# A two-layer graph kernel: the last three score pairs summed by node blocks, and the fourth pair's copies moved at the change of layers

### Which function is being tuned?

```python
def layer0(cur, m):
    head = (m > 0); head = head / sqrt(sum(head * head))
    inc = m + head
    return (inc @ cur) / sum(inc)
def layer1(x, adj):
    attn_a = sigmoid(concat([adj @ x, x]) @ Wa.T + ba)   # attn_b alike
    h = x @ W_sa
    scores = (h @ a_left)[:, None] + (h @ a_right)[None, :]
    e = where(adj != 0, exp(-leaky_relu(scores, 0.01)), 0)
    x_a = e / (sum(e) + 1e-5) @ h
    x_b = adj @ (x @ W_gcnb) + b_gcnb
    return sigmoid(attn_a * x_a + attn_b * x_b)
x = layernorm(x + layer0(x, adj))
x = layernorm(x + layer1(x, adj))
```

### What does the change do?

On ScalarE and VectorE, `cols_hi(3)` and `cols_lo(3)` are moved ahead of `turned_x1_hi(L)` and `turned_x1_lo(L)`, and `exp_hi(0)` comes behind `turned_x1_hi(L)` (as `exp_lo(0)` behind `turned_x1_lo(L)`). At the end, three pairs instead of two are summed block by block; the projections of blocks 12 and 13 come before them, those of 14 and 15 before the last pair of the first block instead of behind it. VectorE no longer issues `combine(i + 1)` between a block's residual sum and its moments, but block after block.

```diff
+    TAIL = 3
...
             x1_to_hi(L - 1)
             h_to_hi(L - 1)
+            cols_hi(3)
+            turned_x1_hi(L)
             exp_hi(0)
-            turned_x1_hi(L)
             relus(2)
             exp_hi(1)
             exps(2)
             h_to_hi(L)
-            cols_hi(3)
             x1_to_hi(L)
...
-                    dve.wait_ge(e_used, NP - 1 + b % GB)
+                    dve.wait_ge(e_used, NP - TAIL + 1 + b % GB)
...
             h_rest(L - 1)
             normed(L)
+            cols_lo(3)
+            turned_x1_lo(L)
             exp_lo(0)
-            turned_x1_lo(L)
             exp_lo(1)
             mask(2)
             h_rest(L)
-            cols_lo(3)
...
-            combine(NG - 1)
             for i in range(NG - 1, n):
-                sigmoid_sum(i)
-                if i + 1 < n:
-                    combine(i + 1)
-                moments(i)
+                combine(i)
                 if i > NG - 1:
                     finish(i - 1)
+                sigmoid_sum(i)
+                moments(i)
             finish(n - 1)
...
-            for m in range(NP - 2):
+            for m in range(NP - TAIL):
...
-            exp_ready(NP - 2)
-            exp_ready(NP - 1)
+            project_g(NB - GB)
+            project_g(NB - GB + 1)
             for r in range(GB):
-                for m in (NP - 2, NP - 1):
+                for m in range(NP - TAIL, NP):
+                    if r == 0:
+                        exp_ready(m)
+                    if r == 0 and m == NP - 1:
+                        project_g(NB - GB + 2)
+                        project_g(NB - GB + 3)
                     for j in range(2):
                         last = exp_blocks(m, j, r)
                 last.then_inc(e_used, 1)
-                if r == 0:
-                    project_g(NB - 2)
-                    project_g(NB - 1)
```

### Where does the old version spend its time?

How to read it: one execution, slowest core, us unless ns; L and a number is a source line. 1 busy time by engine, 2 the same in 40 slices (tenths; PEclk the granted TensorE clock), 3 DMA queues, 4 the chain that set the end, 5 groups by cost and what they waited for, 6 DMA issues and landing times.

```text
span 368.6 us, 6697 instructions
## 1 busy us (share of the span) xinstructions
PE 348.6 (95%) x2508; PEld 328.5 (89%) x2508; DVE 279.3 (76%) x529; ACT 267.8 (73%) x417; POOL 74.9 (20%) x115
## 2 busy tenths in 40 slices
PE   6699999999999999996999999999999999999990
PEld 6699899999999999974989998999998999899990
DVE  3887888888888888879466648986559884589536
ACT  2288888788888885969587676888578886588421
POOL 2325533333344333321000000300003000020003
PEclk9699999999999999998999999999999999999996
DMA  6934333323333331521313220443111723111001
GB/s 224 367 138 149 116 104 132 116 116 114 116 116 114 118 113 49 200 96 57 115 58 116 66 107 0 153 133 114 59 59 58 229 64 109 57 57 59 0 2 57
DMA packets 11779, 38.97 MB, mean 106 GB/s; under 512 B 994, under 2 KB 5092, under 8 KB 9828
## 3 DMA queue, kind: packets, MB, share of 16 engines
q1 hardware_dynamic: 11748, 38.55, 29.9%
HBM read 36.45 MB, written 2.10 MB: 105 GB/s over the span
## 4 chain that ended last, share of the span: by engine, by line
PE 82%; DVE 7%; DMA 3%; ACT 3%; issue 2%; POOL 2%; POOLq 0%; SPq 0%; DVEq 0%; ACTq 0%
PE e_acc L758 15%; PE e_acc L759 15%; PE e_acc L760 15%; PE agg L758 8%; PE agg L760 7%; PE agg L759 7%; PE e_acc L753 7%; DMA rows<-adj 3%; PE g_out L758 2%; PE g_out L760 2%; PE g_out L759 2%; PE g_out L764 1%; ACT pos L310 1%; POOL sl_rows L276 1%; DVE ct_lo L607 1%
## 5 line engine op out<-in xcount | busy, mean ns | idle before, releaser
L758 PE MATMUL e_acc<-x_hi,blk_hi 128*128 128x256 f32 x256 | 76.3, 298 | 0.3 <-DVE x_lo L508 0.3
L758 PE MATMUL e_acc<-h_hi,e_hi 128*128 128x258 f32 x256 | 72.8, 284 | 0.0
L759 PE MATMUL e_acc<-h_lo,e_hi 128*128 128x258 f32 x256 | 72.6, 284 | 0.0
L760 PE MATMUL e_acc<-h_hi,e_lo 128*128 128x258 f32 x256 | 72.4, 283 | 0.0
L760 PE MATMUL e_acc<-x_hi,blk_lo 128*128 128x256 f32 x256 | 72.3, 282 | 0.0
L759 PE MATMUL e_acc<-x_lo,blk_hi 128*128 128x256 f32 x256 | 72.2, 282 | 0.0
L617 DVE TENSOR_TENSOR e_lo<-e,e_hi 128x1024 fp32r<-128x1024 f32 x32 | 39.1, 1223 | 36.6 <-ACT e_hi L400 36.4
L299 ACT CAST blk_hi<-e_acc 128x512 fp32r<-128x512 f32 x64 | 36.9, 581 | 27.0 <-PE e_acc L753 25.7
L758 PE MATMUL agg<-ct_hi,x_hi 128*128 128x512 f32 x128 | 51.6, 403 | 3.5 <-DVE ct_lo L607 3.5
L480 DVE TENSOR_TENSOR blk_lo<-e_acc,blk_hi 128x512 fp32r<-128x512 f32 x64 | 43.6, 683 | 14.6 <-ACT blk_hi L299 14.5
L760 PE MATMUL agg<-ct_hi,x_lo 128*128 128x512 f32 x128 | 51.2, 400 | 0.0
(11 more groups left out here) (103 smaller groups left out, 680.7 us busy)
## 6 DMA issues: line engine op xcount, KB each, us to landing
c<-adj_t SPq DMA_DIRECT2D x32, 512.0 KB, 3.3
rows<-adj SPq DMA_DIRECT2D x15, 1024.0 KB, 4.8
x<-x SPq DMA_DIRECT2D x4, 512.0 KB, 6.8
out<-z SPq DMA_DIRECT2D x3, 512.0 KB, 3.4
rows<-adj SPq DMA_DIRECT2D x2, 512.0 KB, 4.7
w_f<-w_cat SPq DMA_DIRECT2D x1, 518.0 KB, 6.0
out<-z SPq DMA_DIRECT2D x4, 128.0 KB, 1.7
a_bc<-a_sa SPq DMA_DIRECT2D x1, 256.0 KB, 6.1
```

What stands on the lines that cost most here:

```text
L758: nc.tensor.matmul(dst, hi, mv_hi, start=start, stop=False)
L759: nc.tensor.matmul(dst, hi, mv_lo, start=False, stop=False)
L760: return nc.tensor.matmul(dst, lo, mv_hi, start=False, stop=stop)
```

### What were the times without the change?

| what | value |
|---|---|
| median of three runs | 370.62 us |
| profiled execution, its time / its span | 370.78 us / 368.6 us |
| busy TensorE matmul, VectorE, ScalarE, GpSimd | 95%, 76%, 73%, 20% |
| mean granted clock of TensorE | 0.979 |
| distance of starts of e_acc or g_out matmuls (258 columns) | 0.12 us |
| distance of starts of agg matmuls (512 columns), full clock | 0.235 us |
| `cols_hi`, `exp_hi`, `exps` on ScalarE; `cols_lo`, `exp_lo`, `mask` on VectorE | 1.04, 1.05, 1.06; 1.22, 1.23, 1.22 us |
| end: start of a block's first combine step to its z step / to its tanh / to its residual sum | 0.58 / 1.10 / 1.55 us |
| end: residual sum to stats, stats to aggregate, aggregate to the last scaling | 0.45, 0.46, 1.20 us |
| end: starts of the first combine steps of the four blocks | 356.25, 358.14, 360.03, 362.19 us |
| end: logits of blocks 12 and 13 to the first g_out matmul of block 14 | 352.54 to 353.80 us |

### What happened to the run time?

The kernel now needs 1.2% less time.

The changed kernel took 366.47 us (median of four runs, 366.33 to 366.58) against 370.81 us of the kernel before in the same comparison: ratio 0.9878, 95% interval 0.9861 to 0.9896. The profiled execution took 366.58 us with a span of 364.4 us, 4.2 us under the span before.

A forecast was written before the change was run, and what follows sets the result against it. TensorE was taken to bound the kernel up to its last matmul, VectorE's chain behind that. Terms 5.3 - 0.2 + 0.5 = 5.6 us sooner gave 365.0 us, range 364.1 to 366.8 us.

The forecast's parts named there:

- 5.3 us gained at the change of layers: Layer change: fourth sum starts at 166.91 us, first score pair through at 172.6 instead of 177.94 us, 5.3 us sooner.
- 0.2 us given back there: Layer change: the amount subtracted in the sum for later score copies, within a stated 0 to 0.5 us.
- 0.5 us gained at the end: Kernel's end: first combine at 354.2 instead of 356.25 us, but longer blocks; end at 366.0 against 366.5 us.
- the 1.94 us in which it waits for the turned x1: Layer change: ScalarE was to write the fourth pair's hi copy within this 1.94 us wait.
- The clock's share: Layer change: about 1.6 us of the 5.3 us gain comes from TensorE's clock, about 3.7 us from the wait.
- The step that failed: Layer change: first score copies come some 3.3 us later and push those behind them, giving back 0 to 0.5 us.
- the fifth pair's lo copy: After the layer change: forecast at about 172.6 us, just when TensorE asks for it.
- The end: Last blocks: first combine at 354.2 instead of 356.25 us, 2.56 instead of 1.98 us a block, 0.5 us sooner.
- The wait of about 0.6 us for the gates of blocks 12 and 13: Kernel's end: TensorE waits about 0.6 us, as these blocks' logits come behind the last lo scores.
- 14 and 6 matmuls of 0.12 us: Kernel's end: after the next projections at 351.55 us, these matmuls let the first combine start at 354.2 us.
- The way to the other side: Fifth and sixth pair: TensorE stalls, clock falls, 5.3 us lost; longer end blocks cost 1.5 us: 372.1 us; slower 0.02.

### Why was the prediction right, and which term was too small?

The prediction was 365.0 us with a range of 364.1 to 366.8 us. The kernel took 366.47 us: faster, as forecast, inside the range, but 1.5 us above the likeliest case. It summed 5.3 us gained at the change of layers, 0.2 us given back there, and 0.5 us gained at the end: 5.6 us. The traces show 5.3, 1.8 and 0.6 us: 4.1 us.

**The main cause.** The time fell because TensorE no longer stands still for 3.54 us behind the last projection of layer 0 and no longer runs at half clock afterwards. Before, the fourth pair's copies stood last in the hand-made orders of ScalarE and VectorE. With their move alone the kernel took 367.11 us against 370.63 us. In the traces the first score pair is through at 172.49 us instead of 177.94 us: 5.3 us, once the 0.11 us that the trace was ahead already are taken off, just as forecast.

Two readings on the way there were inexact and cost nothing. The forecast has the last projection finish at 166.91 us and a wait of 3.54 us behind it; 166.91 us is its start plus one matmul distance, while the 3.54 us count from its end, 167.07 us. Between starts TensorE lost 3.82 - 0.12 = 3.7 us, which is the figure that the forecast summed. And it had ScalarE write the hi copy in the 1.94 us in which it waits for the turned x1. In the trace the copy takes the place of the first hi scores, at 160.50 us, and the wait of 1.94 us stands behind it, unused; so the first hi scores start 3.15 us later (163.75 instead of 160.60 us). No run puts them into that wait.

**The clock's share.** The forecast put 1.6 us of that down to the clock, which was 0.5 (1.2 GHz) between 173 and 175 us behind the wait and is now 1.0 (2.4 GHz). A kernel as before, with 22 transpositions of a constant in that wait, kept the clock at 1.0, left the fourth sum 3.82 us behind the last projection as before and took 368.97 us against 370.63 us: 1.7 us. So the clock's share follows from the standing still, and isn't a matter of where the copies stand. The Trainium skill, "TensorE: Matmul & The Clock Gate", section "Part 1: The HAM clock gate", says that a gate sets TensorE's clock to one of two rates by how busy the array has lately been. The trace agrees: the clock was 1.0 up to the wait of 3.54 us and 0.5 between 173 and 175 us behind it.

**The step that failed: 0 to 0.5 us given back at the change of layers.** It measured 1.8 us. The forecast followed the delayed score copies through VectorE to the fifth pair's lo copy, rightly found it in time (TensorE had no wait there), and stopped. One pair later TensorE asks for a column that VectorE widens in 0.28 us. Its inputs were ready, but it stood behind that turn's lo scores and mask. ScalarE, at work without a pause since 166.09 us, began the hi scores of that turn at 176.40 us, VectorE's lo scores waited 0.57 us for them, and VectorE reached the column only at 179.74 us. TensorE stood still for 1.54 us, and the lead over the kernel before fell from 5.45 to 3.67 us, and to 3.59 us at the next such transposition. With nothing changed but this column and the next such one put ahead of their turn's lo scores and mask, the changed kernel took 365.15 us instead of 366.47 us: 1.3 us. The other 0.5 us is lost at the same place: in that run 0.66 us still lie between the starts of the last score matmul and the next neighbour sum, against 0.15 us in the kernel before, and the profile puts 0.16 us of it down to a wait for ScalarE's copy of the transposition before. How the rest of that 0.5 us comes about stays open. The Trainium skill, "TensorE: Matmul & The Clock Gate", section "Architectural detail: the array is 16× 32×32, not 1× 128×128", says that ScalarE and VectorE take their instructions strictly first in, first out; the trace agrees, as the column with its ready inputs started 2.85 us after the end of the lo copy that stood three instructions ahead of it (176.89 to 179.74 us), and never overtook the two between.

**The end: right.** Forecast were a first combine 2.0 us sooner, 2.56 us for a block, and 0.5 us in all. Measured from the last lo scores on, the first combine started 2.03 us sooner, blocks started 2.57, 2.56 and 2.55 us apart, and the end came 0.64 us sooner; with the new end alone the kernel took 370.04 us against 370.63 us. The wait of about 0.6 us for the gates of blocks 12 and 13 is there: TensorE's starts are 0.73 us apart (347.23 to 347.96 us) instead of 0.12 us, of which the profile shows 0.45 us as idle. One piece is missing from the forecast's working: its 14 and 6 matmuls of 0.12 us are 2.4 us, and it lets 2.65 us pass; the trace has 2.68 us (347.96 to 350.64 us), as VectorE starts behind the end of the last of them, which takes 0.28 us. That the new VectorE order is a cost that the early start has to pay, 0.8 us of it, was shown by putting the old order back alone: 365.66 us instead of 366.47 us. The old order has VectorE do a block's moments while ScalarE computes the next block's tanh. In the new one a block's residual sum waits for its tanh, and its moments for that sum: in the second block the residual sum started at 354.75 us, 0.04 us after tanh's end (354.29 + 0.42 us), and the moments 0.46 us after the sum that they read, where the old order has 0.33 us from the sum to an instruction that doesn't need it (356.75 to 357.08 us).

**The way to the other side** was that the delayed copies make TensorE stand still again at the fifth and sixth pair and the clock falls there, which would give the 5.3 us back. The first half came true once, ahead of the sixth neighbour sum, for 1.54 us; the second did not: the clock stayed at 1.0 behind it. So 1.8 us went back and not 5.3 us.

### What carries over to other kernels?

When copies are moved ahead on an in-order engine, everything behind them slides, and not only the large ones: list each thing that the bounding engine asks for in the next few turns, the 0.28 us ones too, and look up where each stands in its engine's order. Here an instruction with early inputs and a late place was the first to hurt, and moving it and its like brought 1.3 us. A wait of TensorE is to be priced with the clock behind it; here 3.54 us of standing still cost another 1.6 us by a fall of the clock, and behind 1.54 us the clock did not fall. Before two stages are issued one after the other per block, see which instructions of a block need the one just before: here that cost 0.8 us.

### What was not expected of the hardware?

In the kernel before, TensorE's granted clock at 10 to 20 us, behind a wait of 4.22 us, was 0.66; after, behind a wait of 3.10 us, it was 1.00; and in the changed kernel with the two widened columns issued earlier, behind 4.16 us, it was 0.83. Yet these three traces stand within 0.2 us of each other at the change of layers (last projection at 166.79, 166.68 and 166.63 us). So a good part of the rise of the mean clock from 0.979 to 0.997 in the two profiles has nothing to do with the time gained: the 10 us at 0.66 lose 3.4 us of full clock, the 15 us from 165 us on, at 0.89, only 1.6 us, and only the latter showed in the time. From 10 to 20 us the DMA engines were busy throughout (share 1.02 before, 1.03 after). That a low clock costs only where the others wait for TensorE is how I read this; no run isolated it.

The times scatter differently too. The two kernels in which TensorE stands still for 3.54 us at the change of layers spread over 1.5 us (the kernel before, 370.37 to 371.84 us in 13 runs) and 1.3 us (only the end changed, 369.63 to 370.96 us in 10 runs); the five others, four runs each, lie within 0.16 to 0.30 us. Whether what the clock costs behind the wait differs from run to run is not shown, as one execution of each was profiled.
